# Preparation of a two-layer graph kernel reordered: loads, zeroing, edge lists and casts

**Profile.** The page is one execution under the profiler, slowest core; times in us unless marked ns, Lnnn a source line. Parts: engine busy times, 40 slices in busy tenths (PEclk is TensorE's granted clock), DMA queues, the critical chain, the costliest instruction groups (busy, mean ns, idle before and its releaser), DMA issues.

```text
span 6545.1 us, 157262 instructions
## 1 busy us (share of the span) xinstructions
PE 4284.7 (65%) x60498; PEld 3167.5 (48%) x60498; DVE 4407.5 (67%) x6049; ACT 1542.5 (24%) x6632; POOL 2990.1 (46%) x3158
## 2 busy tenths in 40 slices
PE   1477776888888886666666666666666666666665
PEld 1466665666666664444444444444444444444443
DVE  2899999999999997555445554555445554555444
ACT  2222222666666662000000000000000000000000
POOL 0000000000000002777777777777777777777775
PEclk9688887999999997666666666666666666666666
DMA  4000000222222221100000000000000000000001
GB/s 184 18 5 5 5 5 24 107 110 107 109 109 107 108 109 67 24 14 14 14 14 15 14 14 14 15 14 14 14 14 15 14 14 14 15 14 14 14 14 32
DMA packets 206977, 253.94 MB, mean 39 GB/s; under 512 B 125642, under 2 KB 175771, under 8 KB 204001
## 3 DMA queue, kind: packets, MB, share of 16 engines
q1 hardware_dynamic: 105251, 184.96, 8.2%
q0 software_dynamic: 101680, 68.38, 5.2%
HBM read 218.16 MB, written 34.93 MB: 39 GB/s over the span
## 4 chain that ended last, share of the span: by engine, by line
POOL 41%; DVE 28%; issue 25%; PE 2%; another core or an unknown queue 1%; ACT 1%; DVEq 1%; DMA 1%; POOLq 0%; SPq 0%; ACTq 0%
POOL rows_x L829 41%; DVE node_hot L1728 9%; DVE hot_space L1596 5%; DVE ranks_of L1609 2%; DVE value L1719 2%; DVE value L1712 2%; DVE at_slot L1705 2%; DVE sq_space L1605 1%; DVE sq_space L1587 1%; DVE sq_space L1719 1%; DVE sq_space L1712 1%; DVE rank_now L1612 0%; DVE coef_at L1796 0%; PE bank L1273 0%
## 5 line engine op out<-in xcount | busy, mean ns | idle before, releaser
L829 POOL DMA_INDIRECT rows_x<-h,idx x3125 | 2972.5, 951 | 1005.1 <-issue 993.7
L1273 PE MATMUL bank<-key_rows,ident 125*128 125x512 bf16 x1750 | 916.1, 550 | 687.5 <-DVE at_dst L1752 576.6
L1774 DVE TENSOR_TENSOR pair<-rows_x,bank 128x330 f32<-128x330 f32 x375 | 165.1, 442 | 1760.9 <-PE bank L1287 928.4
L843 POOL MEMSET rows_x<- 128x50 f32 x1 | 0.2, 187 | 2509.1 <-DMA lap_rows<-lap_out 2509.1
L1728 DVE TENSOR_TENSOR node_hot<-node_no,node_now 128x2436 bf16<-128x2436 bf16 (+1 forms) x648 | 910.7, 1406 | 0.0
L1273 PEld LDWEIGHTS bank<-key_rows,ident 125*128 (+1 forms) x1750 | 219.5, 130 | 1374.9 <-DVE at_dst L1752 923.8
L1300 PE MATMUL bank<-coef_at,rows_x 128*32 128x119 f32 x6250 | 367.9, 404 | 711.2 <-DVE coef_at L1796 711.2
L1300 PEld LDWEIGHTS bank<-coef_at,rows_x 128*32 128x32 f32 x6250 | 317.3, 171 | 733.7 <-issue 730.9
L1246 PE MATMUL bank<-node_hot,value 128*99 128x348 bf16 x2988 | 521.7, 315 | 153.2 <-DVE node_hot L1728 153.2
L1752 DVE TENSOR_SCALAR at_type<-bank,part 86x512 bf16<-86x512 f32 x875 | 559.5, 685 | 83.0 <-PE bank L1273 61.1
L1032 ACT COPY z_sb<-bank 128x476 f32<-128x476 f32 x250 | 134.6, 539 | 2031.8 <-PE bank L1300 2031.8
(11 more groups left out here) (201 smaller groups left out, 5620.2 us busy)
## 6 DMA issues: line engine op xcount, KB each, us to landing
at_slot<-slot_rows SPq DMA_DIRECT2D x180, 672.0 KB, 3.7
rows_x<-h,idx POOLq DMA_INDIRECT x3125, 2.3
at_slot<-slot_rows SPq DMA_DIRECT2D x36, 640.0 KB, 3.7
lap_sums<-node_rows POOLq DMA_DIRECT2D x5, 1633.5 KB, 28.1
nei_sums<-node_rows POOLq DMA_DIRECT2D x5, 1584.0 KB, 41.3
h<-hn SPq DMA_DIRECT2D x2, 1568.0 KB, 5.2
u_window<-u_parts SPq DMA_DIRECT2D x125, 24.8 KB, 1.7
windows<-h_parts SPq DMA_DIRECT2D x125, 24.0 KB, 1.7
```

Source lines behind the costliest of these rows:

```text
L829: nc.gpsimd.indirect_dma_start(rows_x[:, i.b, t, 0:F], None, h1_dram, bass.IndirectOffsetOnAxis(ap=idx[:, i.b, t:t + 1], axis=0)).then_inc ...
L1273: nc.tensor.matmul(spread_ps[n % 2][0:rows, 0:e - a], ident16[0:S, i.ds()].broadcast_to([S, rows]), key_rows[0:S, q, a:e], start=True, sto ...
```

**Starting point.**

| what | value |
|---|---|
| median of 3 runs | 6555.8 us (6553.65 to 6557.06) |
| the profiled execution | 6547.03 us, span 6545.1 us |
| preparation, to VectorE's first step of the list loop | 0 to 223.2 us |
| list loop, 400 to 1000 us: VectorE / TensorE / ScalarE busy, of 600 us | 578.41 / 426.16 / 169.58 us |
| one turn of the list loop, by the chain of waits | about 7.2 us |
| bytes moved in 0 to 50 us | 342 GB/s |
| loads: node features, and each of the four edge arrays | 1,562.5 KB each |
| zeros stored for the general path: five of 1,633.5, five of 1,584.0 and five of 99.0 KB | issued first, on GpSimd's queue |
| store of the split features (`h0_parts`), issue to landing | 2,352.0 KB, 7.0 us |

**Computes.**

```python
h = max(layernorm(x), 0)
x = x + segment_sum(edge_weight[:, None] * (h[dst] - h[src]), src, 12500)
h = max(layernorm(x), 0)
msg   = einsum('eb,ebo->eo', w_comp[etype], einsum('ei,bio->ebo', h[src], weight))   # 16 bases
a     = tanh(relu(sum((h[src] @ A1.T + b1) * (h[dst] @ A2.T + b2 + rel_emb[etype]), -1) / sqrt(32)))
nei   = segment_sum(a[:, None] * msg, dst, 12500)
x = x + relu(where(in_degree > 0, nei + h[src[last_edge]] @ self_loop_weight, 0))
```

**Patch.** GpSimd no longer stores zeros into the general path's sums ahead; that now stands inside the general path. The node features wait only for a small memset, and the weights of the edges are loaded with the other edge arrays. The zeros for `window_sums` are stored later, behind `h0_parts`, from one tile of 32 columns repeated 99 times. VectorE works on the edge arrays before the norm. The turns on TensorE stand ahead of the small weight products. The edge columns and `pay_cols` are laid out with the piece as the innermost index, where it was outermost, so the copies out of PSUM write adjacent elements, and the loops read elements that are 125 apart. Two casts of edge arrays, two of the split, and two copies into `pay_cols` move from VectorE to ScalarE, and VectorE's part of `pay_cols` is made between the norm and the weight products. The addition to `chunk_at` moves behind the bucket loop.

```diff
-        idx_all = sb("idx_all", [P, S, TS])
-        rank_all = sb("rank_all", [P, S, TS], BF16)
-        last_all = sb("last_all", [P, S, TS], BF16)
+        idx_all = sb("idx_all", [P, TS, S])
+        rank_all = sb("rank_all", [P, TS, S], BF16)
+        last_all = sb("last_all", [P, TS, S], BF16)
...
 
-        w_cols = tb[1][:].rearrange("p r c -> p (r c)")[:, 0:S * TS].rearrange("p (s t) -> p s t", t=TS)
-        dst_cols = types.bitcast(BF16)[:, 0:S * TS].rearrange("p (s t) -> p s t", t=TS)
-        w_rows_in = tb[0][:].rearrange("p r c -> p (r c)")[:, 0:SE]
+        w_cols = tb[1][:].rearrange("p r c -> p (r c)")[:, 0:S * TS].rearrange("p (t s) -> p t s", t=TS)
+        w_rows_in = node_rows[:].rearrange("p a j f -> p (a j f)")[:, 2 * J * F - SE:2 * J * F]
 
         edges_time.close()
...
-        pay_cols = in_lists("pay_cols", [P, S, LISTED, TS], BF16)
+        pay_cols = in_lists("pay_cols", [P, LISTED, TS, S], BF16)
...
-        work = hot_space[:].bitcast(F32)[:, 0:S * TS].rearrange("p (s t) -> p s t", t=TS)
+        work = sq_space[:, 0:S * TS].rearrange("p (t s) -> p t s", t=TS)
...
-                sp.wait_ge(s_zt, 2)
+                sp.wait_ge(s_zt, 1)
                 for parts, n, dram in node_parts(x):
                     sp.dma_start(xn[parts, 0:n, :], dram).then_inc(s_x, 16)
...
+                sp.dma_start(w_rows_in[0:S, :], edge_weight.rearrange("(s c) -> s c", c=SE)).then_inc(s_wrows, 16)
...
-                sp.dma_start(h0_dram[NP:NT, :], zeros[:, 0:F]).then_inc(s_tst[0], 16)
-                sp.dma_start(yh_dram[NP:NT, :], zeros[:, 0:F]).then_inc(s_tst[1], 16)
-                sp.dma_start(whole(window_sums), zeros[:, 0:NT // P * F]).then_inc(s_wst, 16)
-                sp.dma_start(h1_dram[NP:NT, :], zeros[:, 0:F]).then_inc(s_tails, 16)
-                sp.dma_start(u_dram[NP:NT, :], zeros.bitcast(BF16)[:, 0:3 * M1]).then_inc(s_tails, 16)
+                sp.wait_ge(s_zt, 2)
+                sp.dma_start(h0_dram[NP:NT, :], zero_tile[:, 0:F]).then_inc(s_tst[0], 16)
+                sp.dma_start(yh_dram[NP:NT, :], zero_tile[:, 0:F]).then_inc(s_tst[1], 16)
+                sp.dma_start(h1_dram[NP:NT, :], zero_tile[:, 0:F]).then_inc(s_tails, 16)
+                sp.dma_start(u_dram[NP:NT, :], zero_tile[:].bitcast(BF16)[:, 0:3 * M1]).then_inc(s_tails, 16)
                 if NB * BN < NP:
-                    sp.dma_start(lap_rows[BN + NB * BN:BN + NP, :], zeros[0:NP - NB * BN, 0:M1]).then_inc(s_tails, 16)
-                sp.dma_start(h0_parts[NP:NT, :], zeros.bitcast(BF16)[:, 0:3 * F]).then_inc(s_tails, 16)
+                    sp.dma_start(lap_rows[BN + NB * BN:BN + NP, :], zero_tile[0:NP - NB * BN, 0:M1]).then_inc(s_tails, 16)
+                sp.dma_start(h0_parts[NP:NT, :], zero_tile[:].bitcast(BF16)[:, 0:3 * F]).then_inc(s_tails, 16)
                 for b in range(2):
-                    sp.dma_start(spare[b:b + 1, :], zeros.bitcast(BF16)[0:1, 0:P]).then_inc(s_rowst[b], 16)
-                sp.dma_start(spare[2:3, :], zeros.bitcast(BF16)[0:1, 0:P]).then_inc(s_lapst, 16)
-                sp.wait_ge(s_h0, 1)
-                sp.dma_start(whole(h0_dram[0:NP, :]), hn[:].rearrange("p j f -> p (j f)")).then_inc(s_h0d, 16)
-
+                    sp.dma_start(spare[b:b + 1, :], zero_tile[0:1, :].bitcast(BF16)).then_inc(s_rowst[b], 16)
+                sp.dma_start(spare[2:3, :], zero_tile[0:1, :].bitcast(BF16)).then_inc(s_lapst, 16)
...
-                sp.wait_ge(s_lists, 4)
-                sp.dma_start(w_rows_in[0:S, :], edge_weight.rearrange("(s c) -> s c", c=SE)).then_inc(s_wrows, 16)
+                sp.wait_ge(s_lists, 3)
+                sp.dma_start(chunk_first.rearrange("t s -> s t"), starts[0:S, :]).then_inc(s_liststored, 16)
+                sp.wait_ge(s_window, 2)
                 sp.dma_start(window_row, window16[0:S, :]).then_inc(s_liststored, 16)
                 sp.dma_start(relation_row, types16[0:S, :]).then_inc(s_liststored, 16)
-                sp.dma_start(chunk_first.rearrange("t s -> s t"), starts[0:S, :]).then_inc(s_liststored, 16)
+                sp.wait_ge(s_h0, 1)
+                sp.dma_start(whole(h0_dram[0:NP, :]), hn[:].rearrange("p j f -> p (j f)")).then_inc(s_h0d, 16)
                 sp.wait_ge(s_liststored, 48)
                 for c in range(KD):
                     sp.dma_start(chunk_at[c * KD:(c + 1) * KD, :, :],
                                  chunk_first[4 * c:4 * c + 4, :].unsqueeze(0).broadcast_to([KD, 4, S])).then_inc(s_at, 16)
-                sp.wait_ge(s_split, 1)
+                sp.wait_ge(s_split, 4)
                 sp.dma_start(h0_parts[0:NP, :].rearrange("(p j) f -> p (j f)", p=P),
                              h0_split.rearrange("p j c -> p (j c)")).then_inc(s_splitd, 16)
+                sp.dma_start(window_sums.rearrange("(p j) f -> p j f", p=P),
+                             zero_tile[:, 0:F].unsqueeze(1).broadcast_to([P, NT // P, F])).then_inc(s_wst, 16)
                 sp.wait_ge(s_splitd, 16)
...
+                sp.wait_ge(s_at, 16 * KD)
...
         def _(pool):
-            nc.gpsimd.memset(zeros, 0.0).then_inc(s_zt, 1)
-            nc.gpsimd.memset(xn[:], 0.0).then_inc(s_zt, 1)
+            nc.gpsimd.memset(xn[P - 32:P, tail:J, :], 0.0).then_inc(s_zt, 1)
+            pool.wait_ge(s_zt, 1)
+            nc.gpsimd.memset(zero_tile[:], 0.0).then_inc(s_zt, 1)
             pool.wait_ge(s_zt, 2)
-            for c in range(GT):
-                pool.dma_start(whole(lap_sums[c]), zeros[:, 0:NT // P * M1]).then_inc(s_put[c], 16)
-                pool.dma_start(whole(nei_sums[c]), zeros[:, 0:NT // P * F]).then_inc(s_put[c], 16)
-                pool.dma_start(whole(last_rows[c]), zeros[:, 0:NT // P * 2]).then_inc(s_lastput[c], 16)
...
+                nc.gpsimd.memset(zeros, 0.0).then_inc(s_zt, 1)
+                pool.wait_ge(s_zt, 3)
+                for c in range(GT):
+                    pool.dma_start(whole(lap_sums[c]), zeros[:, 0:NT // P * M1]).then_inc(s_put[c], 16)
+                    pool.dma_start(whole(nei_sums[c]), zeros[:, 0:NT // P * F]).then_inc(s_put[c], 16)
+                    pool.dma_start(whole(last_rows[c]), zeros[:, 0:NT // P * 2]).then_inc(s_lastput[c], 16)
+                for c in range(GT):
+                    pool.wait_ge(s_put[c], BOTH)
+                    pool.wait_ge(s_lastput[c], FIRST)
                 pool.sem_inc(s_gate, 1)
                 with pool.Fori(0, S) as i:
...
             nc.scalar.copy(srcs[0:S, :], srcs[0:S, :].bitcast(I32)).then_inc(s_srcf, 1)
-            deviation(0)
...
-
-
-            for q, kept in enumerate((idx_all, rank_all, last_all, w_cols, dst_cols)):
+            nc.scalar.copy(types16[0:S, :], types[0:S, :]).then_inc(s_window, 1)
+            act.wait_ge(s_chk0, 4)
+            act.sem_inc(s_agate, 1)
+            nc.scalar.activation(window16[0:S, :], chk[0:S, 0:SE], ACT.Identity, bias=first_neg[0:S, 0:1]).then_inc(s_window, 1)
+
+            for q, kept in enumerate((idx_all[:], rank_all[:], last_all[:], w_cols, pay_cols[:, KEPT, :, :])):
                 for g in range(KD):
                     n = min(4, TS - 4 * g)
+                    turned = turned_ps[(q * KD + g) % 3][:, 0:n * S].rearrange("p (t s) -> p t s", t=n)
                     act.wait_ge(s_turned, q * KD + g + 1)
                     act.sem_inc(s_agate, 1)
-                    nc.scalar.copy(kept[:, :, 4 * g:4 * g + n].rearrange("p s t -> p t s"),
-                                   turned_ps[(q * KD + g) % 3][:, 0:n * S].rearrange("p (t s) -> p t s", t=n)).then_inc(s_kept, 1)
+                    ins = nc.scalar.copy(kept[:, 4 * g:4 * g + n, :], turned)
+                    if q == 3:
+                        ins = nc.scalar.copy(pay_cols[:, 1, 4 * g:4 * g + n, :], turned)
+                    ins.then_inc(s_kept, 1)
+                if q == 1:
+                    deviation(0)
+            act.wait_ge(s_h0, 1)
+            act.wait_ge(s_window, 2)
+            act.sem_inc(s_agate, 1)
+            nc.scalar.copy(h0_split[:, :, 0:F], hn[:]).then_inc(s_split, 1)
+            act.wait_ge(s_split, 2)
+            act.sem_inc(s_agate, 1)
+            nc.scalar.copy(h0_split[:, :, F:2 * F], sq).then_inc(s_split, 1)
+
             def base_copy(i):
 
                 act.wait_ge(s_counted, i + 1)
...
                 nc.scalar.copy(list_now[:, i.b, :, :, :].rearrange("p j t c -> p (j t) c"),
-                               pay_cols[:, i.ds(), :, :].rearrange("p s j t -> p (s j t)").unsqueeze(2).broadcast_to([P, LISTED * TS, 2])).then_inc(s_listed, 1)
+                               pay_cols[:, :, :, i.ds()].rearrange("p j t s -> p (j t s)").unsqueeze(2).broadcast_to([P, LISTED * TS, 2])).then_inc(s_listed, 1)
 
             def list_turn(i, after, later):
...
             pe.wait_ge(s_const, 8)
+            for q, rows in enumerate((srcs, ranks, rises, w_rows_in, window16)):
+                if q == 0:
+                    pe.wait_ge(s_srcf, 1)
+                elif q < 3:
```

(144 more changed lines are left out.)

9 lines of the change are left out of this document (removed).

**Outcome.** Faster: a run takes 1.7% less time than it did.

The kernel takes 6441.0 us (median of 4 runs, 6439.56 to 6441.65) against 6555.59 us before (median of 4 runs, one more than in the table of before): ratio 0.9825, 95% interval 0.9808 to 0.9842, 114.6 us less. The list loop's first VectorE step stands at 106.61 us instead of 223.19 us, 116.6 us earlier. The list loop itself, from that step to the check behind it, takes 893.6 us (before 893.3 us), and GpSimd's first gather stands at 2455.22 us instead of 2570.36 us. Nearly all of the gain is therefore made before the list loop, and kept.

What follows compares the result with a forecast made beforehand. The preparation was taken as bound by the last edge array's landing, then VectorE alternating with ScalarE's copies. 6555.8 us, minus 123 for the earlier list loop, plus 25 for the stall, gave 6458 us, between 6425 and 6500.

Steps and rivals of the forecast that it cites:

- The list loop would start at about 100 us: Preparation before the list loop: 13 + 71 + about 16 us of remaining waits, so the loop starts 123 us earlier.
- The five loads: Start of the preparation: 7.8 MB should take about 25 us at 342 GB/s, destinations landing after some 13 us.
- VectorE's remaining work: Preparation: six operations moved to ScalarE take about 14 us off VectorE, leaving 71 us.
- The zeros were said to hold the loads back: Preparation: 90.34 us pass until the last edge array lands behind the zeros, which the change removes.
- The copies out of PSUM: Preparation: ScalarE's 2541 ns copies come near 537 ns; turns, TensorE-bound at 8 us an array, mostly hide behind the norm.
- The zeros of `window_sums` would take 42 us and stall the list loop by about 25 us: List loop's start: 12,672 pieces at 54 ns on 16 engines take 42 us; slot rows queue behind them, stalling about 25 us.
- The list copy with its elements 125 apart could give back up to 150 us: List loop: spread reads add about 1.2 us to 453 ns in each of 125 turns, giving 6608 us; slower given 0.03.

**Why the prediction was right, and which term was mis-sized.**

The kernel got faster because its list loop starts at 106.6 us instead of 223.2 us. This is the main cause, and it falls into three steps, each measured by a kernel that had only what came before it. With the general path's zeros moved alone the list loop starts at 182.8 us (40.4 us gained). With all the rest of the change except the new order of work (the new layout, ScalarE's added operations, the early load of the weights, the smaller memset ahead of the loads, the later `window_sums` zeros and the later addition to `chunk_at`, with the waits that go with them) it starts at 130.4 us (52.4 us). With the new order too, it starts at 106.6 us (23.8 us).

**The list loop would start at about 100 us.** It starts at 106.6 us. The forecast added up 13 us to the landing of the destinations, 71 us of VectorE's work and 16 us of waits. In the trace VectorE's first step on the destinations stands at 23.3 us, its work from there is 65.3 us, and its waits are 18.0 us. That the loads and VectorE's work bound this stretch was right; that the sum came so near is partly luck, since two of its terms were wrong in opposite ways.

- The five loads were taken to last 25 us at 342 GB/s, with the destinations landing at 13 us. They run at 132 GB/s from 15 us on; the destinations are all there at 23 us, the edge types at 47.2 us and the weights at about 58 us. The 342 GB/s were those of the zeros and the loads together (13.89 MB on GpSimd's queue and 3.24 MB on the other from 0 to 50 us before). Loads of 125 rows keep the DMA engines busy to 0.32 only. The sum also had no term for the types: ScalarE's work begins when they land, and 15.3 us of VectorE's 18.0 us of waits are for a square root that ScalarE takes behind that. With the loads issued as 112 and 13 rows, the engines are busy to 1.02, the types land at 32.7 us, that wait is 5.0 us, and the list loop starts at 92.1 us.
- VectorE's remaining work was taken as 71 us and is 65.5 us. The six operations moved to ScalarE were counted; that three of its writes into `pay_cols` would fall from 3.41 to about 1.79 us each in the new layout, where they write adjacent bf16 elements, was not.
- The zeros were said to hold the loads back: putting them back into the kernel after moves the landing of the types by 40.6 us and the list loop by 40.3 us.
- The copies out of PSUM were said to come near 537 ns, the turns to be bound by TensorE at 8 us an array (the author's estimate) and to hide mostly behind the norm. Those of the second array, the ranks, are at 575 ns instead of 2821 ns (the 2541 ns that the forecast started from were a mean with one smaller copy in it), and the copies of all five arrays take 22.7 us, the square root among them, where they took 54 us. TensorE turned the ranks in 4.4 us. But they did not hide: the norm's second half is what waited the 15.3 us.

**The zeros of `window_sums` would take 42 us and stall the list loop by about 25 us.** This is the term that was mis-sized: the zeros take about 9 us, and the stall is nothing. The list loop takes 893.6 us against 893.3 us, and VectorE is busy 18.48 of the 19 us from 121 us on. The zeros have flowed by about 121 us, some 9 us behind `h0_parts`. The step that failed is the price of 54 ns for a piece of 128 bytes: it is the busy time of GpSimd's queue divided by its 101,680 packets, and a packet there is not a piece. The same queue from 0 to 260 us of the kernel before, when it moved only the general path's zeros (packets, MB, share of 16 engines):

```profile
q0 software_dynamic: 1680, 16.98, 15.7%
```

Without these, 100,000 packets and 51.4 MB of the queue's 68.38 MB are left for the 3,125 gathers, each of 128 rows of 128 bytes: 514 bytes a packet on average, four rows. Of the busy time, 5.2% of 16 engines' 6545 us, these zeros took 15.7% of 16 engines' 260 us; the rest is about 4,790 us, or 12 ns for each of the 400,000 rows (an estimate from these shares). At that price 12,672 pieces on 16 engines take 9.5 us, which is about what they took. Without the stall the forecast would have been 6433 us; the 6.6 us by which the list loop starts later than forecast, and some 2 us of spread, lead to the 6441 us measured.

**The list copy with its elements 125 apart could give back up to 150 us.** It went from 454 to 482 ns and stands beside VectorE's work; the loop is not longer. These spread reads, 28 ns more on 454, did not cost ScalarE what spread writes cost it (2821 ns instead of 575 for 500 bf16 elements). The list copy reads each element twice in a row, though, and no run has ScalarE read spread elements once.

What stayed unseen in the forecast is how the parts share the 76 us beside the zeros. Exchanging only the norm and the edge lists moved the list loop by 3.7 us, and putting two casts back on VectorE made it start 3.1 us earlier: undoing such a step alone filled a wait that was there anyway (15.3 us for the square root). Only putting the whole old order back showed the 23.8 us. That the 52.4 us are mostly the copies is read from the traces (33.8 us of it is the shorter stretch of turns and copies); the layout alone, with everything else old, was not run. What the copies are worth depends on the order: with four of the five arrays put back into the old layout inside the new order, the slower copies cost 12.2 us of list-loop start (VectorE's wait for the square root grew from 15.3 to 26.7 us, and the rest hid behind its work), and VectorE's spread reads another 9.5 us.

**What to carry to other kernels.**

Look first at what is issued ahead of the loads: stores that only an untaken branch needs held the first useful work back by 40 us, one for one (landing 40.6 us later, list loop 40.3 us). When a small tile is turned and copied many times, let the copy write adjacent elements (575 ns here instead of 1167 in f32 and 2821 in bf16) and let the many later reads be the spread ones, but check each reader: VectorE paid for reading whole arrays that way (6.2 us instead of 1.8 us), while ScalarE's small copy in each turn of the list loop cost 28 ns more. Undoing the steps of a reordering one at a time can make each look worthless, because each fills the wait that the others leave: here undoing two single steps moved the list loop 3.7 us later and 3.1 us earlier, and undoing the whole order 23.8 us later.

**What the runs showed of the hardware.**

- Loads of 125 rows, one behind the other with no stores beside them, ran at 132 GB/s with a DMA share of 0.32; the same arrays as 112 and 13 rows ran at 239 GB/s with a share of 1.02.
- A piece of 128 bytes cost a DMA engine about 12 ns when GpSimd's queue gathered it from memory, and about 11 ns when it was stored from SBUF (12,672 pieces on 16 engines in about 9 us); both are estimates from the shares and times above. A packet of the gathers held 514 bytes on average.
- ScalarE's copies of 128x500 from PSUM took 575 ns with adjacent writes. With writes 25 elements apart they took 1167 ns in f32 and 2821 ns in bf16: the narrower type was the dearer.
- A VectorE operation that read 3,125 f32 elements (on each of 128 partitions) 25 apart took 6.18 us where adjacent reads took 1.78 us. ScalarE's list copy, with bf16 elements 125 apart and each read twice in a row, cost 28 ns on 454.
